# Layer 1 of a graph network: the edge one-hot by TensorE transposes and ACT copies instead of a DVE comparison

## The chip, the cores and the metric

One core of a Trainium2 chip runs the whole program. The metric is the device time of one launch in microseconds, the median of several runs. A core has five engines with a queue each: PE (TensorE, matmuls; its weight loads are shown as PEld), DVE (VectorE), ACT (ScalarE), POOL (GpSimd) and SP (SyncE). They wait for each other by semaphores only. Matmuls write to PSUM, eight banks of 2 KB a partition, which DVE and ACT read.

## What is computed

Two message passing layers over a graph of 6250 nodes and 100000 edges, sorted by their target `dst`. Layer 0 is a gated update (a two-layer message network and a GRU cell). Layer 1, the one at stake, is attention over incoming edges with 8 heads:

```python
s_u = x @ W_u.T + b_u
s_v = x @ W_v.T
e = s_u[src] + s_v[dst]
e = jnp.where(e >= 0, e, 0.2 * e)
m = jax.ops.segment_max(e, dst, num_segments=n_nodes)
e_exp = jnp.exp(e - m[dst])
denom = jax.ops.segment_sum(e_exp, dst, num_segments=n_nodes)
probs = e_exp / denom[dst]
msg = xh[src] * probs[:, None, :]
out = jax.ops.segment_sum(msg, dst, num_segments=n_nodes)
```

Each layer's result is added to its input and normalised over the 256 features.

## The kernel before

The program runs a setup, layer 0, a phase over nodes, layer 1 (`layer1_phase`) and the output. Layer 1 has 880 tiles of 128 edge slots (P = 128), in 55 groups (XG) of 16 tiles (GROUP); HALF is 8 tiles, a pair is 2 tiles, QUARTER is 4. All edges of a tile go to nodes of one block of 128 targets. Two sets of buffers (`r` = 0 and 1) take turns from group to group. Bodies 0, 1 and the last three are written out; the others are a loop of two groups.

For group g, each engine's program in its own order:

- SP loads, for the group after next, `locb` (the local target number of each edge, sent to all partitions) and `flags`.
- POOL issues 16 indirect gathers (L1466), one for a tile, that bring the source rows X1[src] (264 numbers: 256 features, 8 scores) into `feats[r]`. It works for the group after next, and for each quarter it waits until the aggregation has read the old rows (`agg_done`).
- DVE makes `onehot` (L1578, `find_node`): bf16, node on the partition, edge along the free dimension, from `locb`. PE uses it as weights to look up the target's score (`dst_scores`, L1494, in two halves). It is made one group ahead.
- DVE adds source and target scores (L1589 to L1592), PE turns them (L1501), DVE scans for each node's maximum, first in the tile (L1598, L1599), then over tiles by eight-lane steps (L1661 to L1672) that PE spreads to all partitions with two small matmuls (L1517, L1519; `carries_ready` before them, `carries_turned` after them). While they run, DVE makes `same` (L1581, `find_edge`), the second one-hot: fp32, edge on the partition, node along the free dimension, 16 tiles in one comparison of 128 x 2048. There is one `same`, so DVE waits before it for the previous group's aggregation.
- ACT takes the exp of the fall of the maximum (L1562, `shrink`). DVE does the last scans (L1678 to L1682), PE turns the maxima (L1523), DVE subtracts (L1690, `below`), ACT takes the exp of it as the weights (L1564), and DVE multiplies the gathered features by them, a quarter at a time (L1701).
- PE aggregates (L1532): for each tile `same` as weights times `feats`, two tiles in a PSUM bank `psU`, pairs 0 to 7. DVE adds each pair into `acc` (L1611), in the order: pairs 0 and 1 after the products of quarter 1, then quarter 2's product, pairs 2 and 3, quarter 3's product, pairs 4 to 7. Then come the score steps of the next group (L1589).
- ACT stages `window` for the group after next, eight copies (L1552), after its exp.

The seven banks used are psE, psM, psV and four psU. What runs when is set only by each engine's written order and the semaphores; no scheduler reorders.

## Time and profile before

| what | us |
|---|---|
| median of 3 runs | 4693.43 |
| lowest and highest | 4681.35, 4693.45 |
| the profiled execution | 4686.26 |
| its span on the core | 4684.5 |
| layer 1, from its first to its last steps | about 3232 to 4605 of the span |

The page gives each engine's busy time as a share of the span, groups of instructions by line with the idle time of the engine just before them and what ended it, and the granted clock of TensorE. A row of the timeline gives start, duration, engine, line, operation and tiles, and in brackets how long the engine had been idle. "issue" as a releaser means that no wait is seen in the profile.

### The profile page before, as it was taken

To read this page: it belongs to the slowest core of one execution; us is meant where nothing else is said; L and a number is where in the kernel's file an instruction comes from. 1 tells how busy PE (TensorE), PEld (TensorE's weight loads), DVE (VectorE), ACT (ScalarE), POOL (GpSimd) and SP (SyncE) were. 2 spreads that over 40 slices of the span, in tenths; PEclk is the share of its full clock that TensorE was granted. 3 is DMA by queue.
4 is the path that set the end of the run, shared out by engine and by line. 5 is a ranking of instruction groups with operands and counts; after the bars stand their busy time and mean duration, and the time that the engine had idled before them with its cause. 6 is when DMAs were issued, how large, how long until landed. Compare 5 with 4: busy or idle time off the path is not lost. (4 is left out here: it accounts for less than half of the span.)

```text
span 4684.5 us, 61408 instructions
## 1 busy us (share of the span) xinstructions
PE 3095.6 (66%) x13554; PEld 1900.7 (41%) x13555; DVE 2213.4 (47%) x5019; ACT 908.4 (19%) x2810; POOL 3468.7 (74%) x2948
## 2 busy tenths in 40 slices
PE   2548777877777777777777776884545555555541
PEld 1224444444444444444444443552333333443331
DVE  2553333333333333333333332995766667766665
ACT  0212222222222222222222222332000000000002
POOL 4237888888888888888888886775777777777764
PEclk9768888889888888888889897996777767667765
DMA  8667666667666667666667666565443434444431
GB/s 300 168 235 176 125 132 134 133 126 138 129 133 125 133 131 135 124 133 130 135 125 131 133 133 132 177 202 172 115 113 109 113 113 114 114 112 114 114 102 63
DMA packets 471759, 641.52 MB, mean 137 GB/s; under 512 B 173607, under 2 KB 365635, under 8 KB 467886
## 3 DMA queue, kind: packets, MB, share of 16 engines
q0 software_dynamic: 198144, 339.26, 38.1%
q1 hardware_dynamic: 245994, 254.83, 18.2%
q10 hardware_dynamic: 27588, 47.08, 3.1%
q8 instruction: 10, 0.16, 0.0%
q14 instruction: 23, 0.19, 0.0%
HBM read 448.23 MB, written 192.71 MB: 137 GB/s over the span
## 5 line engine op out<-in xcount | busy, mean ns | idle before, releaser
L935 POOL DMA_INDIRECT S<-l_msum,l_sink x784 | 1284.8, 1639 | 254.2 <-issue 213.0
L1466 POOL DMA_INDIRECT l_feats<-X_rows,l_gsrc x880 | 1039.2, 1181 | 326.9 <-issue 264.6
L918 POOL DMA_INDIRECT l_ga<-A_rows,l_gsrc x784 | 789.7, 1007 | 265.6 <-issue 160.0
L1008 PE MATMUL l_psU<-l_hid,l_same 128*128 128x257 f32 x1568 | 585.9, 459 | 535.6 <-ACT l_hid L1044 505.3
L981 PE MATMUL l_psC<-l_table,l_onehot 128*128 x4728 | 727.4, 295 | 0.0
L1532 PE MATMUL l_psU<-l_feats,l_same 128*128 128x264 f32 x1760 | 553.5, 478 | 169.5 <-DVE l_feats L1701 124.6
L1048 ACT COPY l_msum<-l_psU 128x257 f32<-128x257 f32 x784 | 292.6, 373 | 1889.9 <-POOLq L934 1313.6
L974 PE MATMUL l_psC<-W1cT,l_attrT 64*128 64x256 f32 x1576 | 623.4, 479 | 13.0 <-DMA l_table<-B_rows 13.0
L981 PEld LDWEIGHTS l_psC<-l_table,l_onehot 128*128 128x128 bf16 x4728 | 426.1, 104 | 367.9 <-issue 306.0
L1008 PEld LDWEIGHTS l_psU<-l_hid,l_same 128*128 128x128 f32 x1568 | 267.4, 214 | 666.2 <-ACT l_hid L1044 579.0
L1532 PEld LDWEIGHTS l_psU<-l_feats,l_same 128*128 128x128 f32 x1760 | 409.0, 240 | 306.9 <-issue 216.8
L1122 DVE TENSOR_TENSOR l_hidden<-l_psG,bgate 128x256 f32<-128x256 f32 x147 | 62.4, 425 | 817.4 <-PE l_psG L1023 641.6
L974 PEld LDWEIGHTS l_psC<-W1cT,l_attrT 64*128 64x128 f32 x1576 | 262.2, 208 | 268.0 <-issue 229.6
L1080 DVE TENSOR_SCALAR l_togo<-srcT,spare 128x8 f32 x98 | 25.9, 264 | 700.8 <-POOLq L934 654.5
L1044 ACT ACTIVATE l_hid<-l_ga 128x256 f32<-128x256 f32 x784 | 331.1, 422 | 0.0
L1097 DVE TENSOR_TENSOR l_ga<-l_ga,l_psC 128x256 f32<-128x256 f32 x784 | 308.6, 415 | 45.2 <-PE l_psC L981 21.1
L1611 DVE TENSOR_TENSOR acc<-acc,l_psU 128x264 f32 x440 | 188.3, 428 | 260.1 <-PE l_psU L1532 163.6
L1701 DVE TENSOR_TENSOR l_feats<-l_feats 128x1024 f32<-128x1024 f32 x220 | 264.2, 1222 | 4.6 <-DVE acc L1695 0.5
L1562 ACT ACTIVATE l_shrink<-l_psE 128x8 f32<-128x8 f32 x55 | 9.7, 177 | 1003.4 <-PE l_psE L1519 883.8
L1023 PE MATMUL l_psG<-WhhT,l_xgT 128*128 128x256 f32 x588 | 194.2, 415 | 0.0
L1071 DVE TENSOR_TENSOR l_same<-l_srcb,srcT 128x1024 f32<-128x1024 f32 x99 | 121.1, 1223 | 149.3 <-PE l_psU L1008 143.7
L411 POOL DMA_INDIRECT B_rows<-su_parts,su_rank_i x49 | 47.9, 977 | 128.0 <-DVE su_parts L707 127.1
(346 smaller groups left out, 3390.7 us busy)
## 6 DMA issues: line engine op xcount, KB each, us to landing
l_srcb<-src_rows SPq DMA_DIRECT2D x99, 512.0 KB
l_locb<-lo_rows SPq DMA_DIRECT2D x55, 512.0 KB
S<-su_zeros ACTq DMA_DIRECT2D x24, 1156.5 KB
l_locb<-loc_rows SPq DMA_DIRECT2D x99, 256.0 KB
nd_sums<-S SPq DMA_DIRECT2D x196, 128.5 KB, 2.2
l_attr<-in_edge_attr SPq DMA_DIRECT2D x98, 256.0 KB
GH_rows<-l_hidden SPq DMA_DIRECT2D x49, 384.0 KB
nd_hidden<-GH_rows SPq DMA_DIRECT2D x49, 384.0 KB, 3.1
```

Source lines behind the costliest of these rows:

```text
L918: pool.indirect_dma_start(ga[:, s, :], None, D["A"], bass.IndirectOffsetOnAxis(ap=gsrc[h][:, j % HALF:j % HALF + 1], axis=0)).then_inc(gat ...
L935: pool.indirect_dma_start(D[f"S{j % NTAB}"], bass.IndirectOffsetOnAxis(ap=sink[j // HALF][:, j % HALF:j % HALF + 1], axis=0), msum[:, j % ...
L974: nc.tensor.matmul(pc(j), attrT[j // 4 % 2][side, j % 4 // 2 * P:(j % 4 // 2 + 1) * P], K["W1cT"][side, :], start=True, stop=False)
L981: t = nc.tensor.matmul(pc(j), onehot[j // HALF % 2][:, w, j % HALF, :], flat(table[:, bass.ds(blocks[j % 4] + w, 1), n * H:(n + 1) * H]), ...
L1008: nc.tensor.matmul(psU[j % 2][:, 0:UW], same[j // HALF][:, j % HALF, :], hid[:, j % RING, :], start=True, stop=True).then_inc(agg_done, 1)
L1023: t = nc.tensor.matmul(psG[:, 0:H], xgT[:, k * P:(k + 1) * P], K["WhhT"][:, k, n * H:(n + 1) * H], start=(k == 0), stop=(k == HC - 1))
L1044: nc.scalar.activation(hid[:, j % RING, 0:H], ga[:, j % SLOTS, :], ACT.Relu).then_inc(hid_ready, 1)
L1048: nc.scalar.copy(msum[:, j % RING, :], psU[j % 2][:, 0:UW]).then_inc(msum_ready, 1)
L1097: nc.vector.tensor_tensor(ga[:, s, :], ga[:, s, :], pc(j), ALU.add).then_inc(pre_ready, 1)
L1466: pool.indirect_dma_start(feats[r][:, t, :], None, D["X1"], bass.IndirectOffsetOnAxis(ap=gsrc[r][:, t:t + 1], axis=0)).then_inc(gathered[r ...
L1532: i = nc.tensor.matmul(psU[n % 4][:, 0:XW], same[:, t, :], feats[r][:, t, :], start=(t % PAIR == 0), stop=(t % PAIR == PAIR - 1))
L1701: nc.vector.tensor_tensor(f3, f3, w3, ALU.mult).then_inc(weighted, 1)
```

## The change

`find_edge` goes. A tile's `same` is the transpose of its `onehot` (node by edge becomes edge by node), so PE turns it with an identity in bf16 (`identb`, made once) into a new bank `psS`, eight tiles at a time (`turn_nodes`), and ACT copies the eight tiles from there to `same` in fp32 (`keep_edges`). `same` has now two sets, and both steps are done for group g + 1 in the body of group g:

- PE does half 0 after `dst_scores` half 1, ahead of the turn of the maxima, and half 1 inside the aggregation, after pair 2. Before each eight it waits until the copy of the eight before has emptied `psS`.
- ACT copies half 0 between the exp of `shrink` and the exp of the weights, and half 1 behind the latter, ahead of the window copies. It waits for the transposes and for the aggregation that last read this set.
- DVE waits, before it overwrites `onehot`, until both halves are turned.
- Before the loop both halves of group 0 are turned and copied.

```diff
-        same = m.sb("same", [P, GROUP, P])
+        same = [m.sb(f"same{r}", [P, GROUP, P]) for r in range(SETS)]
+        identb = m.sb("identb", [P, P], BF16)
...
+        psS = m.ps("psS", [P, HALF, P], BF16)
...
+            def turn_nodes(g, half):
+                if not isinstance(g, int) or g or half:
+                    pe.wait_ge(same_ready, 2 * g + half)
+                for t in range(HALF):
+                    i = nc.tensor.transpose(psS[:, t, :], onehot[:, half * HALF + t, :], identb[:, :])
+                i.then_inc(same_turned, 1)
...
+            turn_nodes(0, 0)
+            turn_nodes(0, 1)
             turn_scores(0, 0)
...
                     dst_scores(g + 1, 1 - r, 1)
+                    turn_nodes(g + 1, 0)
...
-                pe.wait_ge(same_ready, g + 1)
+                pe.wait_ge(same_ready, 2 * g + 2)
...
+                    if n == 2 and not last:
+                        turn_nodes(g + 1, 1)
...
+            def keep_edges(g, r, half):
+
+                act.wait_ge(same_turned, 2 * g + half + 1)
+                if not isinstance(g, int) or g >= SETS:
+                    act.wait_ge(agg_done, (g - SETS + 1) * PAIRS)
+                    act.sem_inc(act_waited, 1)
+                nc.scalar.copy(same[r][:, half * HALF:(half + 1) * HALF, :], psS[:, :, :]).then_inc(same_ready, 1)
...
                 nc.scalar.activation(shrink[:, :], psE[:, SHRINK:SHRINK + NH], ACT.Exp).then_inc(shrink_ready, 1)
+                if not last:
+                    keep_edges(g + 1, 1 - r, 0)
                 act.wait_ge(below_ready, g + 1)
                 nc.scalar.activation(feats[r][:, :, H:XW], below[:, :, :], ACT.Exp).then_inc(weights_ready, 1)
+                if not last:
+                    keep_edges(g + 1, 1 - r, 1)
...
+                    dve.wait_ge(same_turned, 2 * g + 2)
                     find_node(g + 1, 1 - r)
...
-                if not first:
-                    dve.wait_ge(agg_done, g * PAIRS)
-                find_edge(g)
```

PE's row of instructions in one of the written-out bodies near the end, before (a name left of the arrow is written; `psV` holds target scores, `psM` and `psE` the small results, `psU` the aggregates):

```order
L1494 MATMUL l_psV<-l_window,l_onehot 128x24 x8
L1517 MATMUL l_psM<-l_carry,l_head_to 128x32
L1519 MATMUL l_psE<-l_drops,l_ones 128x8
L1494 MATMUL l_psV<-l_window,l_onehot 128x24 x8
L1523 MATMUL l_psM<-ident,l_top 128x128
L1532 MATMUL l_psU<-l_feats,l_same 128x264 x16
L1501 MATMUL l_psE<-ident,l_score 128x128
L1505 MATMUL l_psM<-l_ends,l_head_of 8x32
```

The same place on PE in the changed kernel:

```order
L1496 MATMUL l_psV<-l_window,l_onehot 128x24 x8
L1528 MATMUL l_psM<-l_carry,l_head_to 128x32
L1530 MATMUL l_psE<-l_drops,l_ones 128x8
L1496 MATMUL l_psV<-l_window,l_onehot 128x24 x8
L1505 MATMUL l_psS<-l_identb,l_onehot 128x128 x8
L1535 MATMUL l_psM<-ident,l_top 128x128
L1544 MATMUL l_psU<-l_feats,l_same 128x264 x6
L1505 MATMUL l_psS<-l_identb,l_onehot 128x128 x8
L1544 MATMUL l_psU<-l_feats,l_same 128x264 x10
L1510 MATMUL l_psE<-ident,l_score 128x128
L1514 MATMUL l_psM<-l_ends,l_head_of 8x32
```

Eight transposes now stand ahead of the turn of the maxima, and eight more between the sixth and the seventh tile of the aggregation.

DVE's row between the eight-lane steps and `below`, before:

```order
L1671 TENSOR_TENSOR l_drop<-l_forth,l_newmax 8x1
L1672 TENSOR_SCALAR l_drops<-ident,l_drop 8x8
L1581 TENSOR_TENSOR l_same<-column,loX 128x2048
L1678 TENSOR_TENSOR l_picked<-l_psM,l_tile_of 128x32
L1680 TENSOR_REDUCE l_enter<-l_picked 128x2
L1681 SCALAR_TENSOR_TENSOR l_run<-l_flags,l_enter,l_local 128x128
```

The same place on DVE in the changed kernel:

```order
L1696 TENSOR_TENSOR l_drop<-l_forth,l_newmax 8x1
L1697 TENSOR_SCALAR l_drops<-ident,l_drop 8x8
L1699 TENSOR_TENSOR l_picked<-l_psM,l_tile_of 128x32
L1701 TENSOR_REDUCE l_enter<-l_picked 128x2
L1702 SCALAR_TENSOR_TENSOR l_run<-l_flags,l_enter,l_local 128x128
L1703 SCALAR_TENSOR_TENSOR l_top<-l_flags,l_enter,l_run 128x128
```

The comparison between `drops` and `picked` is gone, and `picked`, which waits for PE's two carry matmuls, follows `drops` at once.

## Rows read from the trace of the kernel before

**Rows 1.** The page, part 1: busy us, share of the span, instructions of each engine.

```profile
PE 3095.6 (66%) x13554; PEld 1900.7 (41%) x13555; DVE 2213.4 (47%) x5019; ACT 908.4 (19%) x2810; POOL 3468.7 (74%) x2948
```

**Rows 2.** Groups by line, 3303 to 4446 us: count | busy, mean ns | idle before.

```profile
L1466 POOL DMA_INDIRECT l_feats<-X_rows,l_gsrc x752 | 896.7, 1192 | 246.2 <-issue 225.6 <-PE l_psU L1532 17.0 <-DVE l_gsrc L1574 2.7
...
L1611 DVE TENSOR_TENSOR acc<-acc,l_psU 128x264 f32 x380 | 162.6, 428 | 212.0 <-PE l_psU L1532 131.1 <-issue 57.8 <-DVE acc L1611 19.4
...
L1589 DVE TENSOR_REDUCE l_score<-l_psV 128x128 f32<-128x384 f32 x47 | 26.1, 554 | 30.4 <-DMA l_feats<-X_rows,l_gsrc 30.4
```

**Rows 3.** Timeline (start us, us) of two groups: the comparison L1581, gathers inside it.

```profile
3604.53 2.27 DVE L1581 TENSOR_TENSOR l_same<-column,loX 128x2048 f32<-128x2048 f32 x1
3604.58 3.05 POOL L1466 DMA_INDIRECT l_feats<-X_rows,l_gsrc  x1 [0.30 <-issue]
...
3628.65 2.29 DVE L1581 TENSOR_TENSOR l_same<-column,loX 128x2048 f32<-128x2048 f32 x1
...
3629.31 2.46 POOL L1466 DMA_INDIRECT l_feats<-X_rows,l_gsrc  x1 [0.31 <-issue]
```

**Rows 4.** Timeline, DVE: two pairs of neighbouring score steps.

```profile
3306.51 0.55 DVE L1589 TENSOR_REDUCE l_score<-l_psV 128x128 f32<-128x384 f32 x1
...
3329.19 0.55 DVE L1589 TENSOR_REDUCE l_score<-l_psV 128x128 f32<-128x384 f32 x1
...
4160.14 0.55 DVE L1589 TENSOR_REDUCE l_score<-l_psV 128x128 f32<-128x384 f32 x1
...
4184.03 0.55 DVE L1589 TENSOR_REDUCE l_score<-l_psV 128x128 f32<-128x384 f32 x1
```

**Rows 5.** Windows of one group's aggregation: busy us of each engine, PEclk, DMA.

```profile
3611.30:3615.20 3.90, 3.86 (x9) 3.04 (x10) 1.47 (x2) 0.75 (x4) 2.99 (x4) 0.50 0.51 162
3615.20:3621.40 6.20, 6.04 (x25) 4.17 (x23) 4.67 (x8) 0.00 (x0) 5.20 (x4) 0.98 0.31 87
```

**Rows 6.** Timeline: aggregation, and DVE's fourth pair in two groups.

```profile
3611.34 10.08 PE L1532 MATMUL l_psU<-l_feats,l_same 128*128 128x264 f32 x32 [2.52 <-DVE l_feats L1701]
...
3617.68 0.43 DVE L1611 TENSOR_TENSOR acc<-acc,l_psU 128x264 f32 x1 [0.28 <-issue]
...
4203.46 0.43 DVE L1611 TENSOR_TENSOR acc<-acc,l_psU 128x264 f32 x1 [0.70 <-PE l_psU L1532]
```

**Rows 7.** Line L1466, 3303 to 4446 us: count, duration ns min/median/max.

```profile
L1466 POOL DMA_INDIRECT l_feats<-X_rows,l_gsrc x752: 940/946/3057, 3303.3 to 4444.9; - x188
```

**Rows 8.** Timeline: the carry matmuls and who follows, in group 1 and at 3605.

```profile
3289.25 0.57 PE L1519 MATMUL l_psE<-l_drops,l_ones 8*128 8x8 f32 x2
...
3289.86 0.18 ACT L1562 ACTIVATE l_shrink<-l_psE 128x8 f32<-128x8 f32 x1 [15.52 <-PE l_psE L1519]
...
3605.11 0.57 PE L1519 MATMUL l_psE<-l_drops,l_ones 8*128 8x8 f32 x2
...
3605.61 0.39 PE L1494 MATMUL l_psV<-l_window,l_onehot 128*128 128x24 bf16 x8
3606.84 0.18 ACT L1562 ACTIVATE l_shrink<-l_psE 128x8 f32<-128x8 f32 x1 [21.38 <-PE l_psE L1519]
3606.84 0.19 DVE L1678 TENSOR_TENSOR l_picked<-l_psM,l_tile_of 128x32 f32<-128x32 f32 x1
...
3608.35 0.47 PE L1523 MATMUL l_psM<-ident,l_top 128*128 128x128 f32 x1 [2.35 <-DVE l_top L1682]
...
3609.57 0.31 ACT L1564 ACTIVATE l_feats<-l_below 128x128 f32<-128x128 f32 x1 [2.55 <-DVE l_below L1690]
```

**Rows 9.** Prices elsewhere in the trace: layer 0's bf16 matmuls, transposes, ACT's PSUM copy.

```profile
1003.71 0.83 PE L981 MATMUL l_psC<-l_table,l_onehot 128*128 x6
...
L981 PE MATMUL l_psC<-l_table,l_onehot x4728: 272/273/421, 344.0 to 2884.0; 128*128 x197
...
L1252 PE MATMUL nd_psX<-ident,nd_x x98: 272/273/477, 2937.6 to 3211.4; 128*128 128x128 f32 x98
...
L1048 ACT COPY l_msum<-l_psU 128x257 f32<-128x257 f32 x784 | 292.6, 373 | 1889.9 <-POOLq L934 1313.6 <-PE l_psU L1008 367.6 <-issue 208.7
```

More of the change, by code:

```diff
@@ L1395, in layer1_phase @@
         gathered = [m.sem(f"gathered{r}") for r in range(SETS)]
-        index_ready, onehot_ready, same_ready = m.sem("index_ready"), m.sem("onehot_ready"), m.sem("same_ready")
+        index_ready, onehot_ready, same_turned, same_ready = m.sem("index_ready"), m.sem("onehot_ready"), m.sem("same_turned"), m.sem("same_ready")
         window_ready = m.sem("window_ready")
@@ L1403, in layer1_phase @@
         weighted, agg_done, acc_done = m.sem("weighted"), m.sem("agg_done"), m.sem("acc_done")
-        dve_step, pool_waited = m.sem("dve_step"), m.sem("pool_waited")
+        dve_step, pool_waited, act_waited = m.sem("dve_step"), m.sem("pool_waited"), m.sem("act_waited")
         block = st.enter_context(nc.Block())
@@ L1531, in body @@
                     for t in range(n * PAIR, (n + 1) * PAIR):
-                        i = nc.tensor.matmul(psU[n % 4][:, 0:XW], same[:, t, :], feats[r][:, t, :],
+                        i = nc.tensor.matmul(psU[n % 4][:, 0:XW], same[r][:, t, :], feats[r][:, t, :],
                                              start=(t % PAIR == 0), stop=(t % PAIR == PAIR - 1))
                     i.then_inc(agg_done, 1)
+                    if n == 2 and not last:
+                        turn_nodes(g + 1, 1)
                 if not last:
@@ L1558, in _ @@
                 stage_window(r, r)
+            for half in range(2):
+                keep_edges(0, 0, half)
             def body(g, r, first, last):
@@ L1578, in find_node @@
                 nc.vector.tensor_scalar(onehot[:, :, :], locb[r][:, :, :], K["winid"][:, 0:1], None, ALU.is_equal).then_inc(onehot_ready, 1)
-            def find_edge(g):
-                nc.vector.tensor_tensor(same[:, :, :], K["column"][:, :].unsqueeze(1).to_broadcast([P, GROUP, P]),
-                                        K["loX"][:, bass.ds(g * GROUP, GROUP)].unsqueeze(2).to_broadcast([P, GROUP, P]),
-                                        ALU.is_equal).then_inc(same_ready, 1)
             def take_scores(g, r, c):
@@ L1617, in _ @@
                 stage_index(r, r)
+            nc.vector.tensor_copy(identb[:, :], K["ident"][:, :])
             find_node(0, 0)
```

## The prediction

> **What bounds the kernel now.** The change touches one stage, layer 1, so I read that stage: 55 groups of 16 tiles of 128 edge slots, of which groups 3 to 49 (3303 to 4446 us) are an undisturbed stretch of 47. First the page's busy shares, to see who can be full: POOL leads with 74% of the span and DVE has 47% [rows 1]. Then the groups of instructions of POOL and DVE in that stretch [rows 2]. POOL's 752 gathers took 896.7 us and the idle time before them was 246.2 us, which together is all of the stretch's 1142.9 us, 24.3 us a group. Nearly all of the idle time is "issue": 0.30 us between one gather and the next [rows 3], 752 x 0.30 = 226 us. So POOL issues gathers back to back and never waits for anything worth naming, while DVE waits 30.4 us for gathered rows and 212.0 us for TensorE. POOL's own issue rate is the bound, with DVE's chain close behind.
>
> How close: where DVE's score step follows the last accumulation without a wait for gathers, two score steps stand 23.9 us apart in one place and 22.7 us in another [rows 4]. That is the period of DVE's chain alone, against 24.3 us for POOL. The difference between 22.7 and 23.9 is TensorE's: in the aggregation its granted clock is 0.50 (1.2 GHz) in the first 3.9 us and 0.98 (2.4 GHz) in the rest [rows 5]; where it rises later, DVE waits 0.70 us for the fourth pair instead of 0.28 [rows 6].
>
> Why POOL needs 24.3 us for 16 gathers: the median gather is 0.946 us [rows 7], so 16 x (0.946 + 0.30) = 20.0 us. The rest is gathers that take longer: 896.7 - 752 x 0.946 = 185 us, 3.9 us a group, and some 0.4 us a group of longer gaps. The timeline shows what stretches them. A gather that starts 0.05 us after DVE's comparison into `same` (2.27 us) takes 3.05 us and ends 0.83 us after the comparison; one that starts 0.66 us after it takes 2.46 us and again ends 0.83 us after it [rows 3]. POOL stands still while that comparison runs.
>
> **What the comparison costs POOL.** The comparison lasts 2.28 us, gathers start every 1.25 us, so the first to start inside it does so 0 to 1.25 us after its begin, 0.62 on average. It then takes 2.28 - 0.62 + 0.83 = 2.49 us in place of 0.95: 1.5 us a group (the two rows give 2.1 and 1.5). Without the comparison POOL's period is 24.3 - 1.5 = 22.8 us. In place of it come TensorE and ACT work, and no row shows a gather stretched by either.
>
> **What it costs DVE.** Its 2.27 us start under the wait for `carries_turned` and end with it: the comparison begins at 3604.53, TensorE's carry matmuls should be done at 3605.68 by their rows, and the next DVE step starts at 3606.84, right behind the comparison [rows 3, 8]. With the comparison gone it can start at about 3605.7, 1.1 us earlier. There is a doubt: ACT waits for the same signal, has nothing else to do, and also starts only at 3606.84, whereas in group 1 it starts right at the matmuls' end (3289.25 + 0.57 = 3289.82, ACT at 3289.86) although a comparison was running there too. So in the steady groups the signal itself comes 0.9 to 1.2 us late, for a reason that the rows don't name. If that reason is the comparison together with the gather that it holds up, the full 1.1 us are won; if not, only some 0.1 us. I take 1.1, since the late signal falls together with the comparison's end, and keep 0.1 for the range.
>
> **What is added.** (1) *Eight transposes behind `dst_scores` half 1.* The nearest row is L981, six bf16 matmuls of 256 columns in 0.83 us, of which the last one's own time is 0.27: 0.112 us each at full clock [rows 9], so 0.056 for 128 columns, and double at 1.2 GHz. Here the clock is low: 8 x 0.112 = 0.9 us. They start when the eight score matmuls end, at 3606.0, and end at 3606.9. The next TensorE step, the turn of the maxima, started at 3608.35 and moves to 3607.25: 0.35 us of cover. The upper bound is one after the other at the duration of a single transpose, 0.27 us (L1252) [rows 9]: 2.2 us, which would be late by 0.9 (at the longest one's 0.48, for the low clock, 3.8 us and late by 2.5). I take 0.9 us, since L981 is the same operand type and shape of weights. (2) *The ACT copy of that half.* 128 x 1024 from PSUM. The rows give 0.373 us for 257 columns [rows 9] and 0.18 for 8 [rows 8], 0.78 ns a column, so 0.97 us, an estimate; by the exp's 0.31 us for 128 columns [rows 8] it would be 1.3. It ends at about 3607.9. Behind it on ACT stands the exp of the weights, which ran at 3609.57 and moves to 3608.45: 0.5 us of cover. (3) *Eight transposes after the third pair of the aggregation.* Here nothing hides them: TensorE runs back to back. The clock is mostly high: 8 x 0.056 = 0.45 us, 0.9 where it rises late. DVE had 0.28 us to spare at the fourth pair where the clock rose early, none where it rose late [rows 6]. So DVE's chain grows by about 0.2 us in the one case and 0.45 in the other; the third bound, 2.2 us, would add 1.9. (4) *The second ACT copy* waits for the transposes after the third pair, and behind it stand the window copies for the group after next. They move by some 7 us, to about 3620, and are wanted by the next group's score matmuls, a period after this group's, so not before 3626. No cost; if that cover were gone it would be what ACT is late. (5) *DVE's wait for `same_turned`* before the next one-hot asks for transposes issued a whole group earlier, and the ACT wait for `agg_done` of the group before last is as old: nothing. Behind the first stand DVE's whole scan chain, so if it ever held, it would count in full. (6) *Before the loop* 16 transposes and two copies stand ahead of the first `turn_scores`; DVE waited 11 us there for rows, so 0 to 3 us once; I take 1.
>
> **The sum.** POOL's period falls to 22.8. DVE's chain falls from 22.7 to 23.9 down to 22.7 - 1.1 + 0.2 = 21.8 in the good groups and 23.9 - 1.1 + 0.45 = 23.25 in the bad ones. The slower of the two counts in each group: 22.8 and 23.25, about 23.05 on average, 1.25 less than now. Over 47 groups that is 59 us; the eight groups at the ends, where DVE alone counts, give some 0.9 each, 7 us; the start takes 1 back. 65 us. The profiled execution took 4686.3 us (span 4684.5), so it would take 4621; the median of the runs is 7.1 us above the profiled one, so the forecast is 4628 us, 1.4% faster.
>
> **The Trainium skill against the change.** L981's row shows bf16 matmuls overlapping, 0.112 us apart at 0.27 us each [rows 9]. The Trainium skill, page "TensorE: Matmul & The Clock Gate", section "Part 4: PE-mode transpose", says that a 128 x 128 bf16 transpose took about 275 ns in one kernel's context and that transposing doesn't raise the clock. Taken as a spacing that would be 2.2 us for each eight, an estimate from that page, and it is the slower rival below, whose numbers come from rows.
>
> **Rivals.**
> *The late signal stays (0.24).* For: nothing in the rows says that the comparison makes ACT's signal late. Against: in the steady groups it comes just when the comparison ends. DVE's chain is then 22.7 - 0.1 + 0.2 = 22.8 and 23.9 - 0.1 + 0.45 = 24.25, POOL's is 22.8, and the mean is about 23.5: 0.8 a group, 37 us, 4656.
> *The gain is eaten (0.10).* If TensorE itself is late there, the transposes queue behind what is late, the first ACT copy runs into the exp and costs up to 1 us a group. DVE's chain comes to 23.3 (the mean now) - 0.1 + 0.3 + 0.7 = 24.2: 4693 - 5 = 4688, within 14 us of no change.
> *Slower (0.12).* The transposes run one after the other at 0.27 us. Then the first eight hold the maxima's turn 0.9 us, the second eight hold the fourth pair 1.9, and DVE's chain is 23.3 - 1.1 + 0.9 + 1.9 = 25.0, 0.7 above today's 24.3: 47 x 0.7 = 33, and 4 at the ends, 4730. It decides from about 0.2 us a transpose on. At 0.48 us each it would be worse by another 1.6 a group in the first eight, 4800. For it speaks only that no row shows this very instruction.
> *More than forecast (0.09).* POOL's phase against DVE's feature products (1.22 us each, four a group) shifts, and these stretch the gathers less than today's 2.4 us a group; with DVE's chain at its good 21.8 the period is 22.0: 4693 - 110 = 4583.
> *The forecast's own case has 0.45*, with 4600 to 4650.
>
> **How the numbers follow.** A measurement here tells 0.3%, 14 us, from no change. Faster: 0.45 + 0.24 + 0.09 = 0.78. Same 0.10, slower 0.12. The range takes in the forecast's case, the late signal's and part of the eaten gain: 4598 to 4688.
>
> **What would show it.** In the trace after: 16 gathers with the 2.3 us stretch gone and POOL's mean gather at about 1.10 us instead of 1.192; the transposes' spacing 0.06 to 0.12 us; ACT's `shrink` exp right at the end of the carry matmuls; the ACT copy at 0.97 us and done before `below` is. POOL would begin to wait for `agg_done` or DVE's chain would show no wait for gathers in the bad groups. Wrong would be: ACT's exp as late as before; or gaps on TensorE ahead of the maxima's turn filled by transposes.

## The result and the profile after

The changed kernel takes 5064.53 us, median of four runs (5061.08 to 5068.36), beside 4693.44 for the kernel before: a ratio of 1.0787, 95% interval 1.0752 to 1.0823. It is 371 us slower; the forecast was 4628, and the range ended at 4688. The profiled execution has a span of 5063.9 us.

The page, busy time of each engine, then the costliest group of POOL, one of ACT and one of DVE (busy, mean ns | idle before, what ended it):

```profile
PE 3160.6 (62%) x14434; PEld 1961.5 (39%) x14435; DVE 2095.9 (41%) x4965; ACT 1006.0 (20%) x2920; POOL 3355.1 (66%) x2948
...
L1468 POOL DMA_INDIRECT l_feats<-X_rows,l_gsrc x880 | 926.8, 1053 | 807.9 <-PE l_psU L1544 542.3
...
L1575 ACT CAST l_same<-l_psS 128x1024 f32<-128x1024 bf16 x110 | 111.3, 1012 | 871.5 <-remote 477.5
...
L1711 DVE TENSOR_TENSOR l_below<-l_score,l_psM 128x128 f32<-128x128 f32 x55 | 15.8, 288 | 395.7 <-DMA loc_rows<-su_locpad 377.6
```

Against [rows 1], DVE is busy 117.5 us less and POOL 113.6 us less: what the comparison cost both is gone, for POOL more of it than the forecast's 1.5 us a group (82 us). But the engines now wait. The gathers' group, from 3303 to 4446 us, answers to [rows 2]:

```profile
L1468 POOL DMA_INDIRECT l_feats<-X_rows,l_gsrc x576 | 609.2, 1058 | 531.2 <-PE l_psU L1544 367.7 <-issue 159.2 <-DVE l_gsrc L1602 4.3
```

576 gathers are 36 groups in a stretch that held 47 before: (609.2 + 531.2) / 36 = 31.7 us a group in place of 24.3. POOL was never waiting for TensorE for long; it now waits 10.2 us a group.

One group shows it. Timeline of the changed kernel (start us, us, engine, line; idle before it and what ended it in brackets); rows between are left out:

```profile
3700.93 0.57 PE L1530 MATMUL l_psE<-l_drops,l_ones 8*128 8x8 f32 x2
3701.43 0.39 PE L1496 MATMUL l_psV<-l_window,l_onehot 128*128 128x24 bf16 x8
3701.54 0.18 ACT L1586 ACTIVATE l_shrink<-l_psE 128x8 f32<-128x8 f32 x1 [9.61 <-PE l_psE L1530]
...
3701.66 1.01 PE L1505 MATMUL l_psS<-l_identb,l_onehot 128*128 128x128 bf16 x8
...
3703.04 0.48 PE L1535 MATMUL l_psM<-ident,l_top 128*128 128x128 f32 x1 [0.36 <-DVE l_top L1703]
...
3709.51 0.95 POOL L1468 DMA_INDIRECT l_feats<-X_rows,l_gsrc  x1 [0.30 <-issue]
3712.88 0.29 DVE L1711 TENSOR_TENSOR l_below<-l_score,l_psM 128x128 f32<-128x128 f32 x1 [9.71 <-DMA loc_rows<-su_locpad]
3713.00 1.01 ACT L1575 CAST l_same<-l_psS 128x1024 f32<-128x1024 bf16 x1 [11.29 <-remote]
...
3720.40 1.83 POOL L1468 DMA_INDIRECT l_feats<-X_rows,l_gsrc  x1 [9.95 <-PE l_psU L1544]
...
3721.12 0.61 PE L1505 MATMUL l_psS<-l_identb,l_onehot 128*128 128x128 bf16 x8
...
3721.87 1.01 ACT L1575 CAST l_same<-l_psS 128x1024 f32<-128x1024 bf16 x1 [7.65 <-PE l_psS L1505]
```

The eight transposes are recorded from 3701.66 to 3702.67, and ACT, which waits for nothing else, copies their result at 3713.00. The turn of the maxima is recorded from 3703.04 to 3703.52, and DVE reads it at 3712.88. Both signals come together, 9.4 and 10.3 us late, and 2.4 us after the end of POOL's last gather (3710.46). POOL stops there only because its next gathers need this group's first two pairs, which need this very turn. So the readers of TensorE wait until POOL has nothing left to issue, then POOL waits for TensorE: the two, which used to overlap, run one after the other. TensorE's recorded ends are modelled, so these rows can't tell a late signal from a result that was itself late; "late signal" stands for both here. The releasers that the view names ("DMA loc_rows", "remote") make no sense beside so long a wait: no release on the right engine fitted in time, and such a name is a hint that a signal came late.

The second eight transposes (3721.12, inside the aggregation) are read at once, while POOL is in its first gather after its wait. So one gather being issued isn't enough.

The account of the 379.4 us by which the span grew, from DVE's groups over the whole run. First the kernel before (rows that [rows 1 to 9] don't have), then the changed one:

```profile
L1701 DVE TENSOR_TENSOR l_feats<-l_feats 128x1024 f32<-128x1024 f32 x220 | 264.2, 1222 | 4.6 <-DVE acc L1695 0.5 <-ACT l_feats L1564 0.4
L1611 DVE TENSOR_TENSOR acc<-acc,l_psU 128x264 f32 x440 | 188.3, 428 | 260.1 <-PE l_psU L1532 163.6 <-issue 61.6 <-DVE acc L1611 22.0
L1581 DVE TENSOR_TENSOR l_same<-column,loX 128x2048 f32<-128x2048 f32 x55 | 125.5, 2282 | 0.0
...
L1589 DVE TENSOR_REDUCE l_score<-l_psV 128x128 f32<-128x384 f32 x55 | 30.5, 554 | 44.0 <-DMA l_feats<-X_rows,l_gsrc 32.7 <-DMA x_keys<-su_xkeysT 11.3
...
L1690 DVE TENSOR_TENSOR l_below<-l_score,l_psM 128x128 f32<-128x128 f32 x55 | 15.8, 288 | 46.4 <-PE l_psM L1523 44.4 <-DMA block_words<-su_word_i 2.0
...
L1678 DVE TENSOR_TENSOR l_picked<-l_psM,l_tile_of 128x32 f32<-128x32 f32 x55 | 10.2, 185 | 4.7 <-PE l_psE L1519 2.7 <-DMA upto<-su_edges_to 1.1
```

```profile
L1722 DVE TENSOR_TENSOR l_feats<-l_feats 128x1024 f32<-128x1024 f32 x220 | 263.9, 1220 | 40.1 <-ACT l_feats L1590 39.9
L1634 DVE TENSOR_TENSOR acc<-acc,l_psU 128x264 f32 x440 | 188.2, 428 | 254.1 <-PE l_psU L1544 228.5 <-DVE acc L1634 18.0 <-issue 7.5
...
L1612 DVE TENSOR_REDUCE l_score<-l_psV 128x128 f32<-128x384 f32 x55 | 30.3, 551 | 10.6 <-remote 10.6
...
L1699 DVE TENSOR_TENSOR l_picked<-l_psM,l_tile_of 128x32 f32<-128x32 f32 x55 | 10.5, 192 | 154.3 <-remote 98.1 <-PE l_psE L1530 32.8 <-issue 23.5
```

DVE's idle time ahead of `below` (the reader of the turn) rose from 46.4 to 395.7, +349.3; ahead of `picked` (the reader of the carries) from 4.7 to 154.3, +149.6; ahead of the feature products from 4.6 to 40.1, +35.5, since ACT's late copy stands in front of the weights' Exp. The comparison's 125.5 us are gone, and the waits for the accumulations and ahead of the scores fell by 6.0 and 33.4. The sum is +370. The wait for the carries is new for the most part because the comparison used to stand in it: against the comparison's 125.5 us it costs 24.1 more. So the wait for the turn alone, +349.3, is nearly all of the loss.

### The profile page after: what moved, and what is told of

The parts are those of the page before. It is cut to its first block and busy times, and to the rows that moved or that the text cites. A ratio compares the mean times of both kernels' runs of the same rounds, so it can differ in the third digit from the quotient of the medians.

```text
span 5063.9 us, 63609 instructions
## 1 busy us (share of the span) xinstructions
PE 3160.6 (62%) x14434; PEld 1961.5 (39%) x14435; DVE 2095.9 (41%) x4965; ACT 1006.0 (20%) x2920; POOL 3355.1 (66%) x2948
## 5 line engine op out<-in xcount | busy, mean ns | idle before, releaser
L1468 POOL DMA_INDIRECT l_feats<-X_rows,l_gsrc x880 | 926.8, 1053 | 807.9 <-PE l_psU L1544 542.3
L1575 ACT CAST l_same<-l_psS 128x1024 f32<-128x1024 bf16 x110 | 111.3, 1012 | 871.5 <-remote 477.5
L1722 DVE TENSOR_TENSOR l_feats<-l_feats 128x1024 f32<-128x1024 f32 x220 | 263.9, 1220 | 40.1 <-ACT l_feats L1590 39.9
L1711 DVE TENSOR_TENSOR l_below<-l_score,l_psM 128x128 f32<-128x128 f32 x55 | 15.8, 288 | 395.7 <-DMA loc_rows<-su_locpad 377.6
```

The source lines that it names most:

```text
L1468: pool.indirect_dma_start(feats[r][:, t, :], None, D["X1"], bass.IndirectOffsetOnAxis(ap=gsrc[r][:, t:t + 1], axis=0)).then_inc(gathered[r ...
L1722: nc.vector.tensor_tensor(f3, f3, w3, ALU.mult).then_inc(weighted, 1)
```

## Experiments

Every ratio is to the kernel before, run on the same chip at the same time. Its median was 4664.62 us beside the kernels that took 4894.95, 4721.52, 4933.98 and 4696.30; 4661.95 beside 5012.97, 4764.70, 4863.38 and 5040.10; 4702.82 beside 4728.96, 4712.11, 4699.12 and 4817.31; 4706.17 beside 4649.98, 4558.60, 4755.91 and 4719.12; and 4661.10 beside 4708.73 and 4780.83. So ratios compare, and microseconds of different chips don't; the ranges in the expectations don't allow for that.

### Is it the comparison's absence or the transposes?

**The comparison gone, nothing put in its place.** The kernel before:

```diff
-                if not first:
-                    dve.wait_ge(agg_done, g * PAIRS)
-                find_edge(g)
+                if first:
+                    find_edge(g)
```

> The kernel before, with the comparison into same made only for the first group and then reused (so the later aggregates use the first group's one-hot), and nothing put in its place. Theory A (in the trace of the changed kernel TensorE's small bf16 steps are done only about 1 us after the last gather packet has landed; the comparison used to hold POOL and so gave them a gap without gathers): the gap goes, and the score matmuls alone are late by up to 10 us a group, period about 30 us, 4950 to 5050 us, with the late part between the carry matmuls and the maxima. Theory B (the transposes are what is slow): no transposes here, POOL's period falls by 1.5 us, 4610 to 4640 us as in the prediction.

Measured 4894.95, ratio 1.0488 (1.0368 to 1.0608). Taking away 2.28 us of work a group, and adding none, costs some 230 us. That is below theory A's range and far above theory B's: the loss is there, smaller than expected. Timeline of this kernel:

```profile
3708.22 0.39 PE L1494 MATMUL l_psV<-l_window,l_onehot 128*128 128x24 bf16 x8
3708.32 0.18 ACT L1562 ACTIVATE l_shrink<-l_psE 128x8 f32<-128x8 f32 x1 [16.31 <-PE l_psE L1519]
...
3709.83 0.48 PE L1523 MATMUL l_psM<-ident,l_top 128*128 128x128 f32 x1 [1.22 <-DVE l_top L1680]
...
3713.79 0.95 POOL L1466 DMA_INDIRECT l_feats<-X_rows,l_gsrc  x1 [0.30 <-issue]
3714.62 0.29 DVE L1688 TENSOR_TENSOR l_below<-l_score,l_psM 128x128 f32<-128x128 f32 x1 [4.67 <-DMA block_words<-su_word_i]
```

The turn is read 4.3 us late with no transpose in the loop. Here it comes while POOL still issues, so "until the gathers run dry" isn't the whole rule for when a signal is let go.

**The comparison kept beside the transposes**, its result unused (`find_edge` into a spare bf16 buffer at its old place in the changed kernel).

> The changed kernel with DVE's comparison kept at its old place, into a spare bf16 buffer that nobody reads. Theory A: the comparison holds POOL again, the gathers run dry, and TensorE's steps end with the comparison: about 4700 to 4760 us, and ACT's copy of half 0 begins about 1 to 2 us after the comparison's end. Theory B: the transposes stay slow and the comparison comes on top: 5060 us or more.

4721.52, ratio 1.0116 (1.0071 to 1.0161): more work than in either kernel, and 6.7 points of the 7.9 are back, as theory A had it. Timeline:

```profile
3616.39 2.27 DVE L1610 TENSOR_TENSOR l_spareS<-column,loX 128x2048 bf16<-128x2048 f32 x1
...
3616.93 2.55 POOL L1469 DMA_INDIRECT l_feats<-X_rows,l_gsrc  x1 [0.30 <-issue]
...
3620.08 0.48 PE L1536 MATMUL l_psM<-ident,l_top 128*128 128x128 f32 x1 [1.20 <-DVE l_top L1710]
3620.97 0.29 DVE L1718 TENSOR_TENSOR l_below<-l_score,l_psM 128x128 f32<-128x128 f32 x1 [0.77 <-PE l_psM L1536]
```

The comparison holds one gather for 2.55 us, as in [rows 3]; 0.60 us after that gather's end the turn starts, and it is read 0.41 us after its end. Read together with the pause without any comparison further down, this says that in the kernel before the comparison was a pause in the gathers just ahead of the turn.

### What does the loss grow with?

**One transpose instead of eight**, twice a group (of a group's sixteen tiles of `same` fourteen aren't made anew).

```diff
-                for t in range(HALF):
+                for t in range(HALF if isinstance(g, int) and g == 0 else 1):
                     i = nc.tensor.transpose(psS[:, t, :], onehot[:, half * HALF + t, :], identb[:, :])
```

> The changed kernel with one transpose in place of eight in each half, from group 1 on (the rest of same keeps the first group's values). Theory A: the eight plus eight score matmuls are enough to be caught, so nearly all of the loss stays: 5000 to 5060 us. Theory B: seven eighths of the loss go: 4650 to 4700 us.

4933.98, ratio 1.0572 (1.054 to 1.0603): between the two theories, nearer to A. Most of the loss stays without most of the transposes, but not nearly all.

**Narrow weights**: the kernel without the comparison, each score matmul in two of 64 weight columns.

```diff
-                    i = nc.tensor.matmul(psV[:, t * SVW:(t + 1) * SVW], onehot[:, t, :], window[r][:, t // PAIR, :],
+                    for s in range(0, P, 64):
+                        i = nc.tensor.matmul(psV[s:s + 64, t * SVW:(t + 1) * SVW], onehot[:, t, s:s + 64], window[r][:, t // PAIR, :],
```

> As e1_gone (no comparison, no transposes; same holds the first group's values), and each score matmul is split into two with 64 weight columns, so the weight loads are no longer of 128 bf16 columns in four interleaved chunks. Theory F (that form of weight load is what gathers hold up): no late maxima, period 22.8 us, 4600 to 4640 us. Theory G (any small TensorE step in this place is held up while gathers are in flight, whatever its form): as e1_gone, 4850 to 4950 us, or more, since there are twice as many.

5012.97, ratio 1.0754 (1.0704 to 1.0803): theory G, and more.

**One score matmul a half**: the same kernel with two score matmuls a group in place of sixteen.

> As e1_gone, with one score matmul in place of eight in each half (the other scores keep the first group's values). If each bf16 matmul has its own chance to be caught, the loss shrinks to about an eighth: 4610 to 4660 us. If one is enough to be caught, it stays near 4895 us. If the late step is not the score matmuls at all (the fp32 carry matmuls or the turn of the maxima), it stays near 4895 us too, and the score signal itself is early.

4764.70, ratio 1.0221 (1.0146 to 1.0297): none of the three outcomes; above the first by 100 us, below the others by 130.

**Float32 scores**: the same kernel, `window` in float32 and the identity as weights, four matmuls a half.

> As e1_gone, with four fp32 score matmuls in place of eight bf16 ones in each half (weights are the identity, so the scores are wrong; the fp32 matmuls themselves cost about 1.7 us a half). If bf16 weight loads are what is held up: the turn of the maxima is on time, period about 24 us, 4650 to 4720 us. If any small matmul is: 4850 us or more.

4863.38, ratio 1.0433 (1.0402 to 1.0463): any small matmul is.

**Thin gathers**: the changed kernel with 66 numbers a row in place of 264.

> The changed kernel, whose gathers bring rows of 66 numbers in place of 264 from the second set on (the features are then not the right ones). POOL issues as many gathers and descriptors, a quarter of the bytes moves. If the bytes written to SBUF hold TensorE up, the late signals go for the most part and POOL's rate is the bound: 4620 to 4700 us. If it is POOL's issuing or the number of descriptors, it stays at 5000 us or more.

5040.10, ratio 1.0812 (1.078 to 1.0846), as slow as the changed kernel with a quarter of the bytes.

Read together: bytes don't matter, nor does the type or width of the weights. The trace records a float32 matmul as two instructions, so the float32 kernel has sixteen of them a group, as many as the bf16 one with sixteen matmuls, and loses about as much. By the number of score and transpose records a group:

| kernel | score + transpose records a group | ratio to before |
|---|---|---|
| one score matmul a half | 2 | 1.0221 |
| float32 scores, eight matmuls | 16 | 1.0433 |
| comparison gone alone | 16 | 1.0488 |
| one transpose instead of eight | 16 + 2 | 1.0572 |
| narrow weights | 32 | 1.0754 |
| the changed kernel | 16 + 16 | 1.0787 |

At this place on TensorE the loss grows with the number of small instructions. That need not show at the turn: DVE's waits ahead of `below` are 296.7 us with the comparison gone alone and 294.1 with narrow weights, and what sets those two apart is its waits for the carries, 86.9 and 273.6. More small steps can make more signals late, and not the same one later. With two records the loss is not nothing: there the turn is on time, and it is the aggregation's pairs, from the third on more than the first, that are read late (391.7 us of waits for accumulations, 260.1 in the kernel before).

### Which part of a gather does it?

**POOL busy, no gathers.** In the changed kernel, from group 2 on:

```diff
-                    gather(r, t)
+                    nc.gpsimd.tensor_tensor(feats[r][:, t, 0:2 * P]..., K["ident"]..., K["ident"]..., ALU.add).then_inc(brought[r], 16)
```

> The changed kernel, but from group 2 on POOL's sixteen gathers of a group are sixteen additions of the identity (128x256, float32) into the same tiles, of some 0.7 to 1.0 us each; no rows are gathered in the loop, so the later groups' features are not the graph's. Theory A1 (TensorE's signals wait for transfers that POOL issues): the signals behind the eight transposes come at once, a group is as long as DVE's and TensorE's work, 23 us or under: 4450 to 4650. Theory A2 (they wait for POOL being busy, whatever it does, through its hold on the common port or its own semaphores): late as before, 28 us a group or more: 4850 or more.

**The same loads, issued by SP.** In the changed kernel, from group 2 on, SP issues `feats[r][:, t, :]` from `X1[t * P:(t + 1) * P, :]` under the same waits and POOL does nothing in the loop.

> The changed kernel, but from group 2 on the sixteen gathers of a group are sixteen plain loads of 128 rows of X1 each, in the rows' order, issued by SP into the same tiles under the same waits; POOL does nothing in the loop, and the features are not those of the edges. Theory A1 (issue by POOL): TensorE's signals come at once, 23 us a group or under: 4450 to 4650. Theory A3 (transfers in flight to SBUF, whoever issues them): TensorE's signals are late while these run, 26 us a group or more: 4750 or more, and the lateness ends when the sixteen have landed.

4649.98, ratio 0.9879 (0.9833 to 0.9925), and 4558.60, ratio 0.9685 (0.964 to 0.9729). Timeline of the second:

```profile
3509.15 0.39 PE L1495 MATMUL l_psV<-l_window,l_onehot 128*128 128x24 bf16 x8
...
3509.38 1.01 PE L1504 MATMUL l_psS<-l_identb,l_onehot 128*128 128x128 bf16 x8
...
3510.59 1.01 ACT L1574 CAST l_same<-l_psS 128x1024 f32<-128x1024 bf16 x1 [1.16 <-PE l_psS L1504]
...
3510.76 0.47 PE L1534 MATMUL l_psM<-ident,l_top 128*128 128x128 f32 x1 [0.36 <-DVE l_top L1705]
...
3511.66 0.29 DVE L1713 TENSOR_TENSOR l_below<-l_score,l_psM 128x128 f32<-128x128 f32 x1 [0.77 <-PE l_psM L1534]
...
3517.52 7.97 SPq L1465 DMA_DIRECT2D l_feats<-X_rows  x16
```

ACT reads the transposes 0.20 us after their end, DVE the turn 0.43 us after its. Both times lie in theory A1's ranges. In both kernels, by the semaphore events of the trace, the layer's TensorE steps signal within 0.02 us of their ends at the 90th percentile; in the changed kernel the turn's median is 7.97 us late. So without gathers nothing is late, and the transposes, the scores and their places on TensorE cost nothing of the kind by themselves.

Which part of a gather it is, the two kernels don't tell. A view of stretches with the carries, the transposes and the turn in them shows why: busy us of PE, PEld, DVE, ACT and POOL, the granted clock, the DMA engines' busy share and GB/s. First the additions, then SP's loads, then the changed kernel:

```profile
3503.00:3509.00 6.00, 3.06 (x29) 2.38 (x29) 3.43 (x15) 1.19 (x2) 0.00 (x0) 0.50 0.00 0
```

```profile
3507.00:3511.70 4.70, 2.67 (x21) 2.09 (x21) 2.51 (x12) 1.19 (x2) 0.00 (x0) 0.50 0.00 0
```

```profile
3701.00:3712.90 11.90, 2.15 (x20) 1.57 (x19) 1.55 (x6) 0.18 (x1) 7.32 (x8) 0.50 0.54 152
```

The sixteen additions take 11.35 us, SP issues the sixteen loads in 7.97 us, and both are over before the carries; at the steps that are late in the changed kernel POOL and the DMA engines are idle, where there they are busy for 7.32 of 11.90 us and to 54%. The waits ahead of them are those of the gathers, but they are done sooner. So neither "POOL is busy, whatever it does" nor "rows are in flight, whoever issues them" was tested at that place, though the expectations named both; plain loads issued by POOL weren't run either. That DVE and ACT read every pair and the second transposes on time beside the additions and the loads says little, since in the changed kernel those are on time too. Both runs lack gathers over real edges, so they are no kernels to use. What the second shows besides is the period when nothing is late:

```profile
3502.72 0.55 DVE L1614 TENSOR_REDUCE l_score<-l_psV 128x128 f32<-128x384 f32 x1
...
3524.20 0.55 DVE L1614 TENSOR_REDUCE l_score<-l_psV 128x128 f32<-128x384 f32 x1
```

21.48 us here and 22.91 in the group before it, 22.2 on average.

### Does another place, or a pause, get the gain?

**Everything small behind the turn.** The changed kernel with

```diff
-                if not last:
-                    dst_scores(g + 1, 1 - r, 0)
                 pe.wait_ge(carries_ready, g + 1)
...
-                if not last:
-                    dst_scores(g + 1, 1 - r, 1)
-                    turn_nodes(g + 1, 0)
                 pe.wait_ge(max_ready, g + 1)
                 nc.tensor.transpose(psM[:, 0:P], top[:, :], K["ident"][:, :]).then_inc(max_turned, 1)
+                if not last:
+                    dst_scores(g + 1, 1 - r, 0)
+                    dst_scores(g + 1, 1 - r, 1)
+                    turn_nodes(g + 1, 0)
```

and both `keep_edges` of ACT behind the weights' Exp.

> The changed kernel with the same instructions in another place: both halves of the scores and the first eight transposes stand on TensorE behind the maxima's turn instead of around the carry matmuls, and ACT takes both copies of psS behind the weights' Exp. Nothing is left out. Theory A (the bunch of some 24 to 32 small matmuls and transposes between the carries and the turn is what makes TensorE's signals wait until the gathers run dry; with the bunch out of the way of carries and turn these come on time, and the aggregation, during which POOL waits for TensorE anyway, takes the bunch up): the turn's signal is read by below within 1.6 us, a group falls from 31.6 to under 25 us, the time to 4600 to 4700. Theory B (the hold goes with the bunch: whatever follows it on TensorE is late until the gathers run dry, now the aggregation's first pair): the first pair's result is 8 to 10 us late, a group stays at 30 to 32 us, 5000 to 5100.

**The same for the scores, in the kernel without the comparison.**

> The kernel before without the comparison after group 0 (the later groups add up with group 0's matrix) and with both halves of the scores behind the maxima's turn. Against the kernel that only lacks the comparison (4894.95) it differs in that place alone. Theory A: the 230 us that it lost come back and the comparison's own 1.5 us a group are won: 4580 to 4640. Theory B: the hold goes with the sixteen score matmuls to the aggregation: 4850 to 4950.

**The same for the scores, in the kernel before as it is.**

> The kernel before, comparison and all, with both halves of the scores behind the maxima's turn; nothing is left out. Theory A: the gathers pause for the comparison as before, and ACT's and DVE's starts after the carry matmuls (1.05 us late or more in the kernel before) come at once: 4640 to 4700, at best 1% faster. Theory B: the scores now stand ahead of the first pair while the gathers run again: the first pair is 4 us or more late, 4850 or more.

**Spread through the aggregation**: scores behind pairs 0 and 1, transposes behind pairs 3 and 5.

> The changed kernel with the scores' two halves behind pairs 0 and 1 of the aggregation, and the transposes' eights behind pairs 3 and 5; ACT's copies behind the weights' Exp. Nothing is left out. Theory A: as with all behind the turn, 4600 to 4700, and with less at one place than there. Theory B (held wherever sixteen or more small steps stand together): since eight at most stand together here, it comes out on time too, while the kernel with all of them behind the turn doesn't; the two together tell place from number. If both are slow, the hold is on any small step of TensorE while gathers are issued.

4728.96, 4712.11, 4699.12 and 4817.31; ratios 1.006 (1.0034 to 1.0087), 1.0018 (0.9999 to 1.0036), 0.9994 (0.9971 to 1.0018) and 1.0218 (1.0157 to 1.0278). Place alone, on TensorE and ACT, takes the changed kernel from 1.0787 to 1.006 with the same instructions. In the first two, neither theory as written held: the time came back without the gain. The third lies at the upper edge of theory A's range, at no change, and the last is above it. Timeline of the second, then the accumulations' group of it:

```profile
3516.97 0.47 PE L1519 MATMUL l_psM<-ident,l_top 128*128 128x128 f32 x1 [1.54 <-DVE l_top L1679]
...
3517.87 0.29 DVE L1687 TENSOR_TENSOR l_below<-l_score,l_psM 128x128 f32<-128x128 f32 x1 [0.77 <-DVE l_factor L1683]
...
3519.97 6.86 PE L1531 MATMUL l_psU<-l_feats,l_same 128*128 128x264 f32 x16 [2.10 <-DVE l_feats L1698]
...
3525.76 0.43 DVE L1610 TENSOR_TENSOR acc<-acc,l_psU 128x264 f32 x1 [4.79 <-PE l_psU L1531]
```

```profile
L1610 DVE TENSOR_TENSOR acc<-acc,l_psU 128x264 f32 x440 | 188.3, 428 | 378.6 <-PE l_psU L1531 299.6 <-DVE acc L1610 45.7 <-remote 32.3
```

The turn is now read at once, and the first accumulation waits 4.79 us. DVE's waits for accumulations are 378.6 us where they were 260.1 in the kernel before: what was won ahead of the turn is lost behind it. The delay follows the small steps; that it costs less there because POOL has fewer gathers left to issue fits the rows but wasn't tested by itself. Spreading them is worse than putting them in one place.

**A pause of the gathers.** In the changed kernel:

```diff
+                    if t == HALF:
+                        pool.wait_ge(same_turned, 2 * g + 2 * SETS + 1)
+                        pool.sem_inc(pool_waited, 1)
                     gather(r, t)
```

> The changed kernel, and POOL waits after 8 of its 16 gathers until the next group's first eight transposes are done (same_turned). Theory A: the gathers in flight run dry within 2 to 3 us and TensorE's steps end then instead of after 10: period 20.0 + 2.4 (products) + 3 to 4 (hold) = 25.5 to 26.5 us, 4750 to 4810 us. Theory B: the transposes are as slow without gathers and POOL loses that time too: 5060 us or more.

4696.30, ratio 1.0062 (1.0044 to 1.0079), better than theory A's range. Three lines on POOL take the changed kernel from 1.0787 to 1.0062:

```profile
3719.12 0.48 PE L1538 MATMUL l_psM<-ident,l_top 128*128 128x128 f32 x1 [0.37 <-DVE l_top L1706]
3720.31 0.29 DVE L1714 TENSOR_TENSOR l_below<-l_score,l_psM 128x128 f32<-128x128 f32 x1 [1.06 <-PE l_psM L1538]
3720.43 1.01 ACT L1578 CAST l_same<-l_psS 128x1024 f32<-128x1024 bf16 x1 [2.64 <-PE l_psS L1508]
...
3721.05 0.94 POOL L1468 DMA_INDIRECT l_feats<-X_rows,l_gsrc  x1 [2.04 <-PE l_psS L1508]
3721.34 0.31 ACT L1593 ACTIVATE l_feats<-l_below 128x128 f32<-128x128 f32 x1
```

POOL gives up 2.04 us, and the turn is read 0.71 us after its end in place of 9.4.

**Pauses with all small steps behind the turn**, ahead of the ninth and of the thirteenth gather, until the scores are done; and **the first pause with ACT's copy behind the Exp**, and with the first transposes behind the turn as well:

> The changed kernel with the scores and the first transposes behind the maxima's turn (as in the run with all of them late, 4728.96), and POOL waits ahead of its group's ninth gather until the scores of the group it gathers for are done. Nothing is left out. If a pause of the gathers is what TensorE needs there: the turn, the scores and the first pairs are on time, a group takes 23.0 to 24.0 us, 4620 to 4690, and it beats both kernels. If the pause only moves the wait (POOL's sixteen gathers need 20 us, and a pause of 3 to 5 us makes POOL the bound again): 4690 to 4800.

> As the run before it, with the pause ahead of the thirteenth gather. In the trace of the run with all late POOL had about thirteen gathers out when the turn started, so the pause is shorter here: 4620 to 4690 if a pause at the right place is enough, 4690 to 4800 if it isn't; under the eighth-gather kernel by 10 us or more if the length of the pause decides.

> The changed kernel with POOL's pause ahead of its ninth gather until the first eight transposes have signalled (as in the run that took 4696.30), and ACT takes both copies of psS behind the weights' Exp. Nothing is left out. If the copy's 0.7 us ahead of the Exp is what was left: 0.4 to 0.7 us a group less, 4660 to 4680, which beats both kernels. If POOL's sixteen gathers and the pause are the bound: 4690 to 4710, as without it.

> As the run before it, but the first eight transposes stand behind the maxima's turn, and the pause lasts until that turn has signalled. Eight small steps fewer stand ahead of the turn, and the wait ends one step earlier: if the number of steps ahead of the turn decides, the turn is reported within 1 us and the time is 4650 to 4680; if the steps behind the turn are then held in their stead, ahead of the first pair, 4700 to 4750.

4755.91, 4719.12, 4708.73 and 4780.83; ratios 1.009 (1.0054 to 1.0126), 1.0032 (1.0007 to 1.0058), 1.0099 (1.0083 to 1.0115) and 1.0258 (1.0235 to 1.028). The first three lie in the range that their expectation gave for a pause that doesn't pay; the pause ahead of the thirteenth gather beats the one ahead of the ninth by 37 us, so its place or length counts. The last lies above both of its ranges: the turn is read on time, and the later pairs are late in its stead. None beats the kernel before, and the copy's 0.7 us ahead of the Exp wasn't what was left. Of the eight arrangements that compute the layer in full and put a pause or the small steps elsewhere, the best is the kernel before with its scores late, and that is no change (0.9994). No version here beats both kernels.

## Why the prediction was wrong

**The bound.** Right as an account: POOL's 16 gathers and their gaps fill [rows 2]. But I read "POOL is full" as "shorten POOL and the period falls", and didn't ask what a POOL that is free earlier does to others.

**"POOL stands still while that comparison runs" [rows 3].** Right, and with it gone the median gather is 949 ns and the mean 1053 (forecast 1.10). This was taken as pure cost. It was also a pause of the gathers just ahead of the turn.

**The step that failed** is "In place of it come TensorE and ACT work, and no row shows a gather stretched by either". True, and asked in one direction alone: it isn't TensorE that stretches gathers, it is with gathers running that TensorE's signals come late. The sum had no term for it. The kernel without the comparison shows the failure by itself: forecast by this step -65 us or so, measured +230.

**The doubt.** [rows 8] had the trace of it: ACT, free and waiting for one signal, 1.2 us late in steady groups and on time in group 1. I named three facts, that the signal is late, that it falls together with the comparison's end, and that in group 1 a comparison ran too. I took 1.1 us as won, "since the late signal falls together with the comparison's end". At that signal, the carries', this wasn't far off: with the comparison gone alone ACT's Exp of `shrink` starts within 0.1 us of the matmuls' end in 36 of 55 groups, against 12 of 55 in the kernel before, and DVE waits 86.9 us there, of which 60.9 are the matmuls' own time (the waits in the kernel with SP's loads). What failed is to take it for the only signal that can be late. The lateness turned up at the next one, the turn's, where DVE's waits rose from 46.4 to 296.7 us. Why the comparison makes the carries' signal late stays open; it goes together with scores ahead of the carries, since with these behind the turn and the comparison kept the Exp is on time in 52 of 55 groups.

**DVE's chain** was sized at 21.8 us in the good groups and 23.25 in the bad ones, once nothing else is late; the run with SP's loads has 21.48 and 22.91 in two neighbouring groups. The sum was right to 0.4 us, and none of its terms is what decides.

**The transposes.** Forecast 8 x 0.112 = 0.9 us cold and 0.45 to 0.9 warm; recorded 1.01 and 0.61 us. The trace agrees with the row of layer 0 rather than with the 275 ns of the Trainium skill, page "TensorE: Matmul & The Clock Gate", section "Part 4: PE-mode transpose", as a spacing; as the duration of one it agrees, since the median of one is 0.268 us in the changed kernel. **ACT's copy**: 0.97 forecast, 1.012 measured, but 0.5 us of cover for it was reckoned from its source being on time; late, it stands ahead of the Exp, 35.5 us in all.

**The rivals.** "The gain is eaten" had the mechanism in a clause ("if TensorE itself is late there, the transposes queue behind what is late") and priced it at up to 1 us a group where 8 to 10 stood. The slower rival's mechanism, transposes one after the other, didn't occur. The bound of a late signal was taken from the carries' row, 1.2 us. An unexplained wait has no upper end in the rows until its cause is known, and I put one there.

**What would show it.** "ACT's exp as late as before" was named as wrong; in this timeline the Exp of `shrink` is on time (3701.54) and the turn, one step later, is not. The sign was looked for at one reader only.

## What to carry to other kernels

Before removing a long instruction that blocks another engine, ask who gets through in the meantime; here the kernel without it is 4.9% slower, though nothing was added. A signal that comes late by an amount that no row explains is a term without an upper bound: find out in which groups it is on time and what is different there, before counting on either side of it. With POOL issuing indirect gathers back to back, keep small TensorE steps few and behind the step that others wait for, or let POOL wait at that point; each took some 7 of the 7.9 points back, both together about as much, and none of it made the kernel faster than before the change. And when an experiment takes a suspect away, check that what is put in its place runs at the moment in question: here the additions and the loads didn't.

## What the runs showed of the hardware

While POOL issues indirect gathers back to back, TensorE's records keep their times but its signals come late: 9.4 us at the turn in the group shown, with a semaphore-event median of 7.97 us. With no gathers in the loop they come within 0.02 us. The loss grows with the number of small instructions at this place (ratio 1.0221 at 2 records a group, 1.0787 at 32), and not with the gathers' bytes (1.0812 at a quarter of them) or the weights' type or width.

The Trainium skill, page "SBUF — State Buffer", section "Who interferes with whom", says that TensorE and ACT never wait on anyone for SBUF and that a stalled transfer there is one issued from GpSimd. [rows 3] agree with its second half: what the comparison stalls there is a gather issued by POOL. The first, if read as "nothing GpSimd does can delay TensorE", doesn't describe what is measured here. The same section says that `tensor_tensor` with both inputs in SBUF takes only the shared read port, and infers that descriptor writing, which needs the write port, isn't locked by it; [rows 3] show such an instruction holding a gather until 0.83 us after its end.

Open is what is held, and by which part of a gather, POOL's issuing or the rows in flight. TensorE's steps right after the aggregation (`turn_scores`, `gather_ends`) and most pairs are on time with gathers in flight; in the changed kernel, in 43 of the 45 groups in which the turn is over 3 us late, it is read with no gather being issued and no row in flight, some 2.4 us after POOL's last gather and 1 us after the last row; in the kernel without the comparison, in 12 of 39 such groups, it is read with both going on. Refetching of TensorE's program is unlikely, by the page's queues of the changed kernel, which carry 34 packets in the whole span, setup to output; it was argued from these rows alone and not tested.

```profile
q8 instruction: 11, 0.18, 0.0%
q14 instruction: 23, 0.19, 0.0%
```
